# The order of the SBUF-to-SBUF transfers of an attention stage, one broadcast transfer in place of four, and the order of four weight loads

## What was changed

The order of the side jobs changes, the shift rows' transfers become a job apart (SHIFT_ROW) from the shift's matmul and copy, all twelve STACK transfers of a group move into the second half, SUMS and BACK move 32 pieces of 64 elements instead of 128 pieces of 16, SPREAD becomes one transfer to all 128 partitions (32 for each head) instead of four to 16 partitions each, and NORM comes earlier in both halves. In the channel stage the weights are loaded in the order wk, wq, w2, wvT, each with a semaphore of its own, and each matmul waits for its own weight instead of MIX for all four.

```diff
@@ step() @@
         if half == 0:
             if prep is not None:
                 side += [(0, "QK", dict(g=prep, half=0)), (4, "PART", dict(g=prep, half=0)),
-                         (8, "QK", dict(g=prep, half=1)), (12, "PART", dict(g=prep, half=1)),
-                         *((13 + s, "STACK", dict(g=prep, s=s)) for s in range(3))]
+                         (8, "QK", dict(g=prep, half=1)), (12, "PART", dict(g=prep, half=1))]
             if g > 0 or outs:
-                side += [(6, "SUMS", dict(g=(g - 1) % G, half=1)), (15, "RECIP", {}), (15, "BACK", {}),
-                         (9, "NORM", dict(g=(g - 1) % G, half=0))]
-            side.append((5, "SHIFT", dict(g=g, half=1)))
+                side += [(7, "SUMS", dict(g=(g - 1) % G, half=1)), (15, "RECIP", {}), (15, "BACK", {}),
+                         (5, "NORM", dict(g=(g - 1) % G, half=0))]
+            side += [(5, "SHIFT", dict(g=g, half=1)), (7, "SHIFT_ROW", dict(g=g, half=1))]
...
         else:
-            side += [(6, "SUMS", dict(g=g, half=0)), (25, "RECIP", {}), (25, "BACK", {}), (30, "SPREAD", {})]
+            side += [(6, "SUMS", dict(g=g, half=0)), (20, "RECIP", {}), (20, "BACK", {}), (27, "SPREAD", {})]
             if g > 0 or outs:
-                side += [(3, "SPREAD", {}), (22, "NORM", dict(g=(g - 1) % G, half=1))]
+                side += [(3, "SPREAD", {}), (14, "NORM", dict(g=(g - 1) % G, half=1))]
             if maxi is not None:
-                side.append((2, "SHIFT", dict(g=maxi, half=0)))
+                side += [(2, "SHIFT", dict(g=maxi, half=0)), (7, "SHIFT_ROW", dict(g=maxi, half=0))]
             if prep is not None:
                 side.append((28 if g == 1 else 4, "VALUES", dict(g=prep)))
-                side += [(1 + 4 * (s - 3), "STACK", dict(g=prep, s=s)) for s in range(3, SLOTS)]
+                side += [(8 + 2 * s, "STACK", dict(g=prep, s=s)) for s in range(SLOTS)]
@@ buffers @@
-            sums = sb("sums", [P, HALF // 32], f32)
-            rsum = sb("rsum", [P, HALF // 32], f32)
+            sums = sb("sums", [8 * GROUP, HALF // 8], f32)
+            rsum = sb("rsum", [8 * GROUP, HALF // 8], f32)
@@ SyncE @@
-                        if kind == "SHIFT":
-                            sp.wait_ge(prep_drained, before("prep", w, 1, 2))
+                        if kind == "SHIFT_ROW":
+                            sp.wait_ge(prep_drained, before("prep", w, 1, 1))
...
-                            for h in range(GROUP):
-                                sp.dma_start(rsum_b[32 * h:32 * h + DH, :],
-                                             rsum_row[h:h + 1, :].unsqueeze(1).to_broadcast([1, DH, HALF])).then_inc(sums_spread, 16)
+                            sp.dma_start(rsum_b[:, :], rsum_row[:, :].unsqueeze(1).to_broadcast([GROUP, 32, HALF])).then_inc(sums_spread, 16)
@@ channel stage @@
-                for dst, src in ((wq_sb, wq2), (wk_sb, wk2), (wvT_sb, wvT2), (w2_sb, w2)):
-                    sp.dma_start(dst[:, :, :], src).then_inc(weights_in, 16)
+                sp.dma_start(wk_sb[:, :, :], wk2).then_inc(wk_in, 16)
+                sp.dma_start(wq_sb[:, :, :], wq2).then_inc(wq_in, 16)
+                sp.dma_start(w2_sb[:, :, :], w2).then_inc(w2_in, 16)
+                sp.dma_start(wvT_sb[:, :, :], wvT2).then_inc(wvT_in, 16)
...
-                            pe.wait_ge(weights_in, 16 * 4)
+                            pe.wait_ge(wk_in, 16)
```

More of the change, by code:

```diff
@@ L240, in head_order @@
     o.add("SHIFT", g=0, half=0)
+    o.add("SHIFT_ROW", g=0, half=0)
     return o
@@ L496, in work @@
                             wait(sp, rsum_done, before("RECIP", w))
-                            sp.dma_start(sums[:, :], on[DH:P:32, w["g"], half_of(w)].rearrange("p (j e) -> p j e", j=32)).then_inc(sums_in, 16)
+                            sp.dma_start(sums[:, :], on[DH:P:32, w["g"], half_of(w)].rearrange("p (j e) -> p j e", j=8)).then_inc(sums_in, 16)
                         if kind == "BACK":
                             sp.wait_ge(rsum_done, before("RECIP", w))
-                            wait(sp, sums_spread, before("SPREAD", w, 16 * GROUP))
-                            sp.dma_start(rsum_row[:, :].rearrange("p (j e) -> p j e", j=32), rsum[:, :]).then_inc(rsum_back, 16)
+                            wait(sp, sums_spread, before("SPREAD", w, 16))
+                            sp.dma_start(rsum_row[:, :].rearrange("p (j e) -> p j e", j=8), rsum[:, :]).then_inc(rsum_back, 16)
                         if kind == "SPREAD":
@@ L707, in work @@
                         if kind == "NORM":
-                            dve.wait_ge(sums_spread, before("SPREAD", w, 16 * GROUP))
+                            dve.wait_ge(sums_spread, before("SPREAD", w, 16))
                             dve.tensor_tensor(on[:, w["g"], half_of(w)], on[:, w["g"], half_of(w)], rsum_b[:, :],
@@ L865, in build @@
             out_ps = pb("out_ps", [P, 2, HALF])
-            weights_in = sem("weights2_in")
+            wk_in, wq_in, wvT_in, w2_in = (sem(f"{name}_in") for name in ("wk2", "wq2", "wvT2", "w2"))
             const_pool = sem("const2_pool")
@@ L1114, in work @@
                         if kind == "SCORES":
+                            pe.wait_ge(wq_in, 16)
                             pe.wait_ge(chain_out, before("SCORES", w, 4, 2))
@@ L1128, in work @@
                         if kind == "UNITE":
+                            pe.wait_ge(wvT_in, 16)
                             pe.wait_ge(chain_out, before("UNITE", w, 4, 4))
@@ L1156, in work @@
                                 pe.wait_ge(rows_out_dve, before("ROWS", w, 1, 2))
+                            pe.wait_ge(w2_in, 16)
                             pe.wait_ge(out_out, before("OUT", w, 1, 1))
```

## The computation

```python
h = take(table, x)                                   # [8, 1024, 192]
q, k, v = heads of layernorm(h) @ Wq.T, Wk.T, Wv.T   # 12 heads of 16
scores = where(causal, q @ k.T * 16**-0.5, -inf)
h = h + (softmax(scores) @ v) @ Wo.T
y = layernorm(h)
Q, K, V = split(y @ W1_w + W1_b)                     # heads of 16 channels
w = softmax(Q.T @ K / sqrt(1024))                    # over channels, not tokens
y1 = layernorm_global(y + (w @ V.T) @ W2_w + W2_b)
h = h + layernorm_global(y1 + experts(y1))           # experts: 2 of 8
```

## Where the time went without the edit

| | before |
|---|---|
| time, median of 3 runs | 1838.71 us (1838.4 to 1839.18) |
| the profiled execution, its own time | 1846.88 us |
| its span | 1845.1 us |
| TensorE busy | 1695.0 us (92%) |
| VectorE busy | 1035.2 us (56%) |
| ScalarE busy | 854.3 us (46%) |
| GpSimd busy | 426.5 us (23%) |
| transfers q and k parts to their stacks | 144 + 144 issues of 128 KB, 5.2 and 5.7 us to landing |
| SPREAD transfers | 192 issues of 32 KB |
| shift row transfers | 96 issues of 4 KB |

### One profiled run, no edit

The page is one execution under the profiler, slowest core; times in us unless marked ns, Lnnn a source line. Parts: engine busy times, 40 slices in busy tenths (PEclk is TensorE's granted clock), DMA queues, the critical chain, the costliest instruction groups (busy, mean ns, idle before and its releaser), DMA issues. The chain is left out here.

```text
span 1845.1 us, 28981 instructions
## 1 busy us (share of the span) xinstructions
PE 1695.0 (92%) x10362; PEld 1097.4 (59%) x10362; DVE 1035.2 (56%) x2275; ACT 854.3 (46%) x1883; POOL 426.5 (23%) x437
## 2 busy tenths in 40 slices
PE   4789899999999999999999779888699999999998
PEld 2234344453544444535444268887599999999994
DVE  4676577766777777677778236765422332223215
ACT  1165466565665665666656522333233433333331
POOL 3265321212222212122221122211202220222020
PEclk9699899999999998999999988998699999999998
DMA  2555555545444555454454300000312210222004
GB/s 56 69 80 78 70 48 53 52 45 45 43 43 49 48 53 50 47 45 43 42 50 37 14 14 1 1 1 1 106 32 65 64 46 18 64 64 57 8 1 137
DMA packets 78192, 84.92 MB, mean 46 GB/s; under 512 B 26258, under 2 KB 51220, under 8 KB 78068
## 3 DMA queue, kind: packets, MB, share of 16 engines
q1 hardware_dynamic: 74996, 77.01, 32.5%
q0 software_dynamic: 3072, 6.30, 1.6%
HBM read 31.75 MB, written 6.29 MB: 21 GB/s over the span
## 5 line engine op out<-in xcount | busy, mean ns | idle before, releaser
L621 ACT ACTIVATE prob<-score_ps 128x512 f32<-128x512 f32 (+3 forms) x1152 | 509.1, 493 | 364.6 <-PE score_ps L786 360.4
L688 DVE TENSOR_REDUCE maxima<-max_ps 128x1 f32<-128x512 f32 (+3 forms) x912 | 552.7, 652 | 199.9 <-PE max_ps L769 173.2
L764 PE MATMUL max_ps<-ks,qs 96*128 96x512 bf16 (+3 forms) x1152 | 364.4, 341 | 36.2 <-DVE maxima L688 23.6
L786 PE MATMUL score_ps<-qs,ks 98*128 98x512 bf16 (+3 forms) x1152 | 365.4, 337 | 6.3 <-DMA qs<-shift_row 3.2
L573 POOL TENSOR_SCALAR_AFFINE_SELECT prob<-prob 128x512 f32<-128x512 f32 x192 | 126.5, 659 | 668.4 <-ACT prob L621 668.3
L1639 PE MATMUL z_ps<-pj,act_h 128*128 128x192 f32 x1536 | 278.2, 326 | 0.0
L1406 ACT ACTIVATE act_h<-fc_ps,fcb 128x512 f32<-128x512 f32 x192 | 131.9, 687 | 312.7 <-PE fc_ps L1626 312.6
L786 PEld LDWEIGHTS score_ps<-qs,ks 98*128 98x128 bf16 x1152 | 103.6, 99 | 271.3 <-ACT prob L621 170.9
L1639 PEld LDWEIGHTS z_ps<-pj,act_h 128*128 128x128 f32 x1536 | 256.3, 189 | 12.7
L804 PE MATMUL o_ps<-prob,v 128*17 128x512 f32 (+3 forms) x2304 | 247.4, 502 | 8.6 <-POOL prob L573 8.0
L1626 PE MATMUL fc_ps<-x1T,fc_high 128*128 128x512 f32 x576 | 223.1, 442 | 5.2 <-DVE fc_low L1485 5.2
(11 more groups left out here) (179 smaller groups left out, 1823.6 us busy)
## 6 DMA issues: line engine op xcount, KB each, us to landing
qs<-part SPq DMA_DIRECT2D x144, 128.0 KB, 5.2
ks<-part SPq DMA_DIRECT2D x144, 128.0 KB, 5.7
pj<-in_pj_w SPq DMA_DIRECT2D x16, 576.0 KB, 5.6
rsum_b<-rsum_row SPq DMA_DIRECT2D x192, 32.0 KB
fc_raw<-in_fc_w SPq DMA_DIRECT2D x16, 384.0 KB, 3.6
fc_raw<-in_fc_w SPq DMA_DIRECT2D x32, 192.0 KB, 3.7
out_rows<-nrm SPq DMA_DIRECT2D x16, 384.0 KB, 3.1
qs<-shift_row SPq DMA_DIRECT2D x96, 4.0 KB
```

What stands on the lines that cost most here:

```text
L621: act.activation(prob[:, w["before"].get("BLOCK", 0) % PROBS, w["h"], c:HALF], score_ps[:, w["before"].get("SCORE", 0) % SCORE_BANKS, c:HALF],
L688: dve.tensor_reduce(maxima[:, w["t"], w["h"]:w["h"] + heads, w["c"]:w["c"] + 1].rearrange("p h c -> p (h c)"), max_ps[:, n % MAX_BANKS, 0: ...
L764: ins = pe.matmul(max_ps[:, n % MAX_BANKS, keys * i:keys * (i + 1)], qs[0:STACK, w["g"], w["h"] + i, P * w["t"]:P * (w["t"] + 1)], ks[0:ST ...
L786: pe.matmul(score_ps[:, w["before"].get("SCORE", 0) % SCORE_BANKS, c:HALF], ks[:, w["g"], w["h"], P * w["kt"]:P * (w["kt"] + 1)], qs[:, w[ ...
```

## On the chip

The kernel now needs 12.1% more time.

| | before | after |
|---|---|---|
| time, median of 4 runs | 1838.56 us (1837.27 to 1839.18) | 2060.91 us (2058.9 to 2062.14) |
| span of the profiled execution | 1845.1 us | 2058.6 us |
| first matmul of the channel stage | 1072.3 us | 1287.5 us |

The changed kernel takes 1.1209 times as long as before (95% interval 1.119 to 1.1229). The first matmul of the channel stage starts 215.2 us later, and the spans differ by 213.5 us: the loss is in the attention stage, all of it. (The profiled execution before took 1846.88 us, 8 us above the median; the one after took 2060.35 us, its median. So the medians differ by more than the spans, by 222.4 us.)

The account below looks back on a forecast made before the run. The prediction took TensorE as the limit in the attention stage, idling mostly for VectorE's maxima. Its terms, 6 + 3 + 5.5 = 14.5 us off 1838.7, gave 1824 us, 8 times in 10 between 1813 and 1839 us.

Parts of the forecast that it names:

- four source rows share the reading out: SPREAD at the attention's end: one transfer with four source partitions shares the sources, taking 3.5 us, a gain of 3 us.
- slow single SPREAD: Attention steps: 256 KB at 29 GB/s take 9 us and delay twelve stacks, 1848 us; slower by over 0.2%: 0.09.
- The gain in the attention: Attention steps: most of VectorE's eight waits before NORM (19.2 us) go, only some reach TensorE, about 6 us gained.
- The tail of the attention: End of the attention: the last SPREAD to NORM takes 3.5 us instead of 6.5 us, a gain of 3 us.
- The channel stage: MIX, idle 6.93 us, waits for wk alone and starts when reached; wq holds SCORES a little; a gain of 5.5 us.

## Afterwards

### Why the prediction was wrong

I had forecast 1824 us, a gain of 14.5 us from three terms. The kernel took 2060.91 us, 222 us more than before.

The main cause is that the one broadcast transfer reads 256 KB out of four neighbouring partitions, which together gave only 25 GB/s. This transfer, SPREAD, copies the four rows of reciprocals, in partitions 0 to 3, to 32 partitions each. As one transfer of 256 KB it moved 25 GB/s, so that the vector operation that needs it (NORM) started 12.6 us after the issue, and every one of the 48 NORMs waited, 272.9 us in all. VectorE has the row maxima behind NORM in its order, so TensorE waited 156.7 us for maxima, and its mean clock in the attention fell from 0.97 to 0.90. With nothing changed but the four source rows moved from partitions 0, 1, 2, 3 to 0, 4, 8, 12, the same transfer, on the same number of DMA engines, went at 96 GB/s, NORM followed after 4.5 us, and the kernel took 1789.41 us (one run, on a chip on which the kernel before took 1847.42 us).

The rows lay in partitions 0 to 3 before the change as well, and SPREAD moved no more than 29 GB/s then. What the change added is twice the bytes at that rate (32 target partitions for each row instead of 16), less room before NORM, and one transfer, a little slower still. With all the rest of the change in place, SPREAD as four transfers of 32 KB took 1806.06 us, as four of 64 KB 1993.78 us and as one of 256 KB 2060.91 us.

- **The step that failed: four source rows share the reading out, so one transfer takes 3.5 us.** The trace before showed that sixteen busy DMA engines moved only 29 GB/s from one source partition, against 115 GB/s for the stacks; I put that down to the one partition and took four partitions to be four sources. The limit is one for the four neighbouring partitions together. The rates of SPREAD follow the spread of its source rows and not the engines: one partition, sixteen engines, 31 GB/s (256 KB in four transfers); partitions 0 to 3, four engines, 25 GB/s; partitions 0 to 15, sixteen engines, 94 GB/s; partitions 0, 4, 8 and 12, four engines, 96 GB/s; every eighth of 128 partitions, sixteen engines, 174 GB/s. The Trainium skill's page "SBUF — State Buffer", section "Door 1: The DMA port swizzle", has this rule: partitions 0 to 3 are behind one DMA port, 0 to 15 behind four, and it lists 27.6 and 104 GB/s for them, measured with 1 MiB; the 25 and 94 GB/s of these traces come near them.
- **I also had not seen that the one transfer uses four engines.** Its DMA share is 0.23 to 0.25, four sixteenths. The Trainium skill's page "DMA: Bandwidth & Descriptors", section "Why a DMA increments its semaphore by 16 and not by 1", says that a transfer gets the largest number of engines, up to 16, that divides the slowest dimension (of more than one element) of both its source and its target, here 4 and 128; the trace agrees. But this did not cost the time: four engines brought 96 GB/s once the rows lay apart.
- **The price of a slow transfer was mis-sized, as its main path was left out.** I named a slow single SPREAD (256 KB at 29 GB/s, 9 us) as the way to the slower side, close to the 10.5 us that 256 KB take at the measured 25 GB/s. But I priced it only through late stacks, at half a microsecond in each of 32 steps (there are 24, one for each of 8 sequences and 3 groups of heads), and got 1848 us. The late stacks were there at about that price: TensorE waited 15.3 us for them in the steps, where it had not before. What I left out is NORM in VectorE's order. It stands 10 or 11 score matmuls behind SPREAD while the transfer needs 12.6 us, and the maxima stand behind NORM: that added 133 us of waiting in the steps and a lower clock with it (53 us more busy time for the same matmuls). With four transfers of 256 KB in all, at 31 GB/s and so close to the case that I had priced, the kernel took 1993.78 us, not 1848. The single transfer alone, put into the kernel before, cost 149 us (1986.07 us); in the new order it cost 255 us.
- **The gain in the attention was there, but not for the reason given, and mis-sized.** I took 6 us, because NORM's waits would go. With SPREAD alone put back to the four transfers of before, the kernel took 1806.06 us, 31 us less than the kernel before in the same job, some 4 us of it in the channel stage. NORM's waits stayed, in all 40.0 us for 40.3; TensorE's for maxima fell from 23.6 to 7.2 us. Up to the last scores of the attention TensorE's idle time fell from 44.2 to 35.8 us and its busy time, at a clock of 0.99 instead of 0.97, from 883.6 to 858.3 us. The profile of the kernel before is of an execution 8 us above its median, so a part of this difference is its own. Which part of the new order brings the gain was not tried.
- **The tail of the attention, a gain of 3 us.** I took 3.5 us from the last SPREAD to its NORM instead of 6.5 us. It took 12.5 us. The NORM before it was late too, and TensorE waited 13.5 and 6.6 us for the two instead of 0.7 and 5.4 us: the tail became 14.5 us longer. With the source rows apart the last NORM follows after 4.5 us, TensorE waits 4.5 us for it instead of 5.4, and the tail is 2.6 us shorter than before (21.9 for 24.5 us).
- **The channel stage, a gain of 5.5 us.** The first use of a weight there (MIX) had waited 6.93 us for all four weights. That wait went, and the second (SCORES) began 5.0 us earlier, counted from the stage's first matmul (16.3 for 21.3 us). From the stage's first matmul to the first of the experts, the two kernels with the old loads took 249.4 and 249.1 us and the six with the new ones 244.1 to 248.2 us, 245.5 on average; the changed kernel itself had the longest. So the mechanism was right, and the gain of the stage was 1 to 5 us, 4 on average.

### What to carry to other kernels

Before a transfer inside SBUF is made one, ask where its source rows lie: a few rows that are read many times should be apart (every fourth partition here), as four neighbouring ones shared one rate here, whatever the number of engines. A broadcast to more partitions than the consumer needs is not free either: out of such rows the second 128 KB cost 188 us here. A DMA share near a simple fraction (0.25) told here how many engines a transfer had, and GB/s beside it whether they were held up; the number of issues says nothing about either. And what an operation on a side path waits for is paid by what stands behind it in its engine's order, so a transfer's time should be known before its consumer is moved nearer to it.

### What the runs showed of the hardware

- One DMA engine moved 24 GB/s when it had a source group of partitions to itself (96 GB/s at a share of 0.25) and about 2 GB/s when sixteen shared one (31 GB/s at a share of 1.01): a DMA share near 1 was no sign of bytes moving.
- A stop of TensorE cost more than its length: in that of 6.66 us before 538.61 us the granted clock fell to 0.50, and it stayed there until 542 us, with TensorE at work again. Over the steps of the attention 147 us of added idle time came with 53 us of added busy time for the same matmuls.
- Loads of 145.5 KB over 97 partitions went at 24 GB/s with a DMA share of 0.07, about one engine of sixteen (kernel before, 1082 to 1087 us). By an estimate from this rate each takes 6.2 us, and there are two of them, wk and wq; that fits a first use of a weight 8.7 us after the first issue where it waits for wk alone, and 15.5 us where it waits for all.
